# Second attention of a vision tower: heads in pairs on the halves of the array, fp32 scores in place of stacked high and low parts

## What was changed

Heads 2j and 2j+1 of the second attention become a pair. Their scores are plain fp32 matmuls straight from the turned queries and keys: head 2j lies on partitions 0 to 63, head 2j+1 on 64 to 127, and the matmuls of the two alternate, into two score banks. Their mixes write partitions 0 to 63 and 64 to 127 of one context bank, with 64 columns of values each, and alternate too; one copy on ACT takes both. The stacks, the functions that made the high and low parts, and their semaphores go. The transposed probabilities get four buffers in place of two, the values of both attentions two sets in place of one. All tables of places are new, the loads of weights on the SP queue are ordered by such a table as well, and the first attention's heads keep their instructions.

```diff
 
 AG, FG = AH // 2, FH // 2
 
-FD_OVER = 32
 
 
 LAST = IMAGES - 1
+BANKS_S, BANKS_T, BANKS_C, BANKS_Q = 2, 2, 2, 2
+PROBTS = 4
 PERIOD = 20
 
...
+PAIRED = ("score", "mix", "ctx_copy")
+HEADS_ON_PE = {
+    "a": {"turn_p": 2.362, "mix": 4.334, "score": 0.173},
+    "f": {"turn_p": 3.99, "mix": 3.998, "score": 0.684},
+}
...
 for n, head in enumerate(HEADS):
     head.n = n
+    head.first = head.att or head.i % 2 == 0
+    head.unit = HEADS[n - 1].unit + head.first if n else 0
 HEAD = {(head.kind, head.img, head.i): head for head in HEADS}
...
-def in_order(table, of, heads, once):
+def in_order(table, of, heads, heads_of, once):
 
     items = [(at, what, img, i) for img in range(IMAGES) for what, places in placed(img, table, of).items()
              for i, at in enumerate(places)]
-    items += [(head.at + lag, what, head.n, 0) for head in HEADS for what, lag in heads[head.att].items()]
+    for head in HEADS:
+        own = heads_of.get((head.kind, head.img), {})
+        for what, lag in heads.get(head.kind, {}).items():
+            if head.first or what not in PAIRED:
+                items.append((head.at + (own[what][head.i] if what in own else lag), what, head.n, 0))
     items += [(at, what, 0, i) for what, places in once.items() for i, at in enumerate(places)]
     return [item[1:] for item in sorted(items, key=lambda item: item[0])]
...
+def mixed(kind, img, i):
+
+    n = scored(kind, img, i)
+    return HEADS[n - 1].unit + 1 if n else 0
...
-        values_full = sb("values", [128, 2 * TILES * V_W + FD_OVER])
-        values = values_full[:, 0:2 * TILES * V_W].rearrange("p (n e) -> p n e", n=2)
-        v1, v2 = (values[0:ROWS, n, :].rearrange("p (t e) -> p t e", t=TILES) for n in range(2))
+        values = sb("values", [128, 4, TILES * V_W])
+        v1, v2 = ([values[0:ROWS, 2 * p + n, :].rearrange("p (t e) -> p t e", t=TILES) for p in range(2)]
+                  for n in range(2))
...
-        probt = [sb(f"probt{i}", [ROWS, TILES, COLS]) for i in range(2)]
+        probt = [sb(f"probt{i}", [ROWS, TILES, COLS]) for i in range(PROBTS)]
...
-        stack = [[sb(f"stack{i}{a}", [128, 3, COLS], F32R) for a in range(2)] for i in range(2)]
...
-        def context_of(n, rows):
-
-            return bank_c[n % 2][0:rows, 0:COLS]
+            eng.sem_inc(s_q_free[BANK_USE[use] % BANKS_Q], 1)
+
+        def context_of(unit, rows):
+
...
+            def bank_s_free(n):
+
+                user = HEADS[n - BANKS_S] if n >= BANKS_S else None
+                if user and user.att:
+                    pe.wait_ge(s_logit, attention_heads_before(user.n + 1))
+                elif user:
+                    pe.wait_ge(s_exp, user.n + 1)
+
             def score(n):
 
-                head, before = HEADS[n], HEADS[n - 2] if n >= 2 else None
-                if before and before.att:
-                    pe.wait_ge(s_logit, attention_heads_before(n - 1))
-                elif before:
-                    pe.wait_ge(s_exp, n - 1)
+                head = HEADS[n]
+                bank_s_free(n)
                 if head.att:
                     h = head.i
                     pe.wait_ge(s_qkt, ev(head.img, CHUNKS, chunk_of(h)))
                     turned_head = qkt_fourth[h // 4] if h % 4 == IN_GROUP else qkt[chunk_of(h) % 2]
                     q, k = turned_head[:, 0, :], turned_head[:, 1, :]
-                else:
-                    f = head.i
-                    pe.wait_ge(s_high, ev(head.img, FH, f))
-                    pe.wait_ge(s_low, ev(head.img, FH, f))
-                    by_dve = head.img == LAST
-                    pe.wait_ge(s_lowq[by_dve], low_queries(head.img, f, by_dve))
-                    st = stack[f // 2 % 2][f % 2]
+                    for r in range(TILES):
+                        ins = nc.tensor.matmul(bank_s[n % BANKS_S][0:ROWS, r * COLS:(r + 1) * COLS],
+                                               q[:, TILE_AT[r]], k, start=True, stop=True)
+                    ins.then_inc(s_score, 1)
+                    return
+
+                bank_s_free(n + 1)
+                pe.wait_ge(s_ft, ev(head.img, FH, head.i + 1))
+                qk = turned_qk[head.i // 2 % 2]
                 for r in range(TILES):
-                    o = bank_s[n % 2][0:ROWS, r * COLS:(r + 1) * COLS]
-                    if head.att:
-                        ins = nc.tensor.matmul(o, q[:, TILE_AT[r]], k, start=True, stop=True)
-                    else:
-
-                        nc.tensor.matmul(o, st[:, 0, TILE_AT[r]], st[:, 1, :], start=True, stop=False)
-                        ins = nc.tensor.matmul(o, st[:, 0, TILE_AT[r]], st[:, 2, :], start=False, stop=True)
-                ins.then_inc(s_score, 1)
+                    for a in range(2):
+                        rows = slice(a * FD, (a + 1) * FD)
+                        ins = nc.tensor.matmul(bank_s[(n + a) % BANKS_S][0:ROWS, r * COLS:(r + 1) * COLS],
+                                               qk[rows, 0, TILE_AT[r]], qk[rows, 1, :], start=True, stop=True)
+                        if r == 1:
+                            ins.then_inc(s_score, 1)
 
             def transpose_p(n):
 
                 pe.wait_ge(s_prob, n + 1)
-                after(pe, s_pte[n % 2], n // 2)
+                after(pe, s_pte, n + 1 - BANKS_T)
                 for kt_ in range(TILES):
                     for r in range(TILES):
                         ins = nc.tensor.transpose(
-                            bank_t[n % 2][0:ROWS, kt_ * COLS + r * ROWS:kt_ * COLS + (r + 1) * ROWS],
+                            bank_t[n % BANKS_T][0:ROWS, kt_ * COLS + r * ROWS:kt_ * COLS + (r + 1) * ROWS],
                             prob[n % 4][:, r, TILE_AT[kt_]], ident[0:ROWS, 0:ROWS])
                 ins.then_inc(s_pt, 1)
 
             def mix(n):
 
                 head = HEADS[n]
-                pe.wait_ge(s_pte[n % 2], n // 2 + 1)
-                after(pe, s_ctx, n - 1)
+                pe.wait_ge(s_pte, n + 1 if head.att else n + 2)
+                after(pe, s_ctx, head.unit + 1 - BANKS_C)
                 if head.att:
                     if head.i == 0:
                         for part in s_v1:
                             pe.wait_ge(part, ev(head.img, TILES, 1))
                     for kt_, keys in enumerate(KEYS):
-                        ins = nc.tensor.matmul(context_of(n, AD), v1[0:keys, kt_, head.i * AD:(head.i + 1) * AD],
-                                               probt[n % 2][0:keys, kt_, :], start=(kt_ == 0), stop=(kt_ == 1))
-                else:
-                    if head.i == 0:
-                        pe.wait_ge(s_v2, ev(head.img, 4, 3))
-                    for kt_, keys in enumerate(KEYS):
-                        first = ((TILES + kt_) * FH + head.i) * FD
-                        ins = nc.tensor.matmul(context_of(n, FD + FD_OVER),
-                                               values_full[0:keys, first:first + FD + FD_OVER],
-                                               probt[n % 2][0:keys, kt_, :], start=(kt_ == 0), stop=(kt_ == 1))
+                        ins = nc.tensor.matmul(context_of(head.unit, slice(0, AD)),
+                                               v1[head.img % 2][0:keys, kt_, head.i * AD:(head.i + 1) * AD],
+                                               probt[n % PROBTS][0:keys, kt_, :], start=(kt_ == 0), stop=(kt_ == 1))
+                    ins.then_inc(s_pv, 1)
+                    return
+
+                if head.i == 0:
+                    pe.wait_ge(s_v2, ev(head.img, 4, 3))
+                for kt_, keys in enumerate(KEYS):
+                    for a in range(2):
+                        f = head.i + a
+                        ins = nc.tensor.matmul(context_of(head.unit, slice(a * FD, (a + 1) * FD)),
+                                               v2[head.img % 2][0:keys, kt_, f * FD:(f + 1) * FD],
+                                               probt[(n + a) % PROBTS][0:keys, kt_, :],
+                                               start=(kt_ == 0), stop=(kt_ == 1))
                 ins.then_inc(s_pv, 1)
 
             for what, a, i in PE_ORDER:
...
             def turned(img, j):
 
-                use, last_user = (img, "ft", j), ev(img, FH, 2 * (j - 2) + 1)
+                use = (img, "ft", j)
                 q_full(act, use)
-                after(act, s_low, last_user)
-                if img == LAST:
-                    for by_dve in range(2):
-                        after(act, s_lowq[by_dve], min(last_user, low_queries(img, 2 * (j - 2) + 1, by_dve)))
+                after(act, s_score, scored("f", img, 2 * (j - 2) + 1))
...
             def pt_copy(n):
 
                 act.wait_ge(s_pt, n + 1)
-                after(act, s_pv, n - 1)
-                nc.scalar.activation(probt[n % 2][:, :, :].rearrange("p a n -> p (a n)"),
-                                     bank_t[n % 2][0:ROWS, 0:2 * COLS], ACT.Copy).then_inc(s_pte[n % 2], 1)
```

(244 more changed lines are left out.)

969 lines of the change are left out of this document (562 added, 407 removed).

## What the kernel has to compute

```python
def _L0_ffn_ref(x, qkv_w, qkv_b, q_norm_w, q_norm_b, k_norm_w, k_norm_b, wg_w, wg0_w, wg1_w, proj_w, proj_b):
    ...
    qkv = (x @ qkv_w + qkv_b).reshape(B, N, 3, H, HD)
    ...
    q = _layernorm(q, q_norm_w, q_norm_b)
    k = _layernorm(k, k_norm_w, k_norm_b)
    attn = jax.nn.softmax(jnp.einsum('bhqd,bhkd->bhqk', q * scale, k), axis=-1)
    o = jnp.einsum('bhqk,bhkd->bhqd', attn, v)
    o = jnp.transpose(o, (0, 2, 1, 3))
    ...
    o = (masked_gates[..., None] * o).reshape(B, N, H * HD)
    return o @ proj_w + proj_b
```

## The kernel as it stood

| what | value |
|---|---|
| time, median of 3 runs | 623.89 us (622.15 to 624.06) |
| the profiled execution | 621.85 us |
| span of its slowest core | 620.1 us (cores 616.0 to 620.1) |
| PE busy | 571.8 us (92%) |
| PE weight loads busy | 529.4 us (85%) |
| DVE busy | 464.3 us (75%) |
| ACT busy | 433.9 us (70%) |
| POOL busy | 368.8 us (59%) |
| chain that ended last | PE 65%, ACT 8%, DVE 8%, POOL 5% |

### Profiler output for the unedited kernel

The page is one execution under the profiler, slowest core; times in us unless marked ns, Lnnn a source line. Parts: engine busy times, 40 slices in busy tenths (PEclk is TensorE's granted clock), DMA queues, the critical chain, the costliest instruction groups (busy, mean ns, idle before and its releaser), DMA issues.

```text
span 620.1 us, 13169 instructions; the slowest of 8 cores (616.0 to 620.1 us)
## 1 busy us (share of the span) xinstructions
PE 571.8 (92%) x3894; PEld 529.4 (85%) x3894; DVE 464.3 (75%) x1493; ACT 433.9 (70%) x1296; POOL 368.8 (59%) x425
## 2 busy tenths in 40 slices
PE   8575889999999999999999999999999999987687
PEld 7465777988999999988999999998999899876577
DVE  1627477887878878887887778887878887888781
ACT  2335765877897688786878687778776888773383
POOL 4006435766776567565866577765757685767461
PEclk9777899999999999999999999999999999999687
DMA  8789230120004000300003000400000000000000
GB/s 151 142 127 243 41 78 2 32 47 2 2 1 88 1 3 1 68 21 1 2 23 66 1 2 2 88 1 2 1 12 2 2 1 2 10 3 10 1 2 11
DMA packets 26727, 20.01 MB, mean 32 GB/s; under 512 B 10694, under 2 KB 26075, under 8 KB 26465
## 3 DMA queue, kind: packets, MB, share of 16 engines
q1 hardware_dynamic: 26657, 19.17, 15.4%
HBM read 17.75 MB, written 1.41 MB: 31 GB/s over the span
## 4 chain that ended last, share of the span: by engine, by line
PE 65%; ACT 8%; DVE 8%; issue 5%; POOL 5%; SPq 5%; DMA 2%; DVEq 0%; ACTq 0%; POOLq 0%
PE bank_q L1043 14%; PE bank_c L1199 9%; PE bank_t L1177 7%; PE bank_q L1114 6%; PE bank_s L1164 5%; PE bank_c L1192 5%; PE bank_q L1021 4%; PE bank_q L1050 4%; PE bank_q L1132 4%; PE bank_s L1167 2%; PE bank_s L1168 2%; ACT prob L1303 2%; PE bank_q L1123 2%; POOL ss L1774 2%; ACT ximg L1339 2%
## 5 line engine op out<-in xcount | busy, mean ns | idle before, releaser
L1783 POOL TENSOR_TENSOR prob<-prob,rec 99x394 f32<-99x394 f32 x160 | 141.0, 885 | 91.2 <-DVE rec L1664 44.8
L1312 ACT ACTIVATE probt<-bank_t 99x396 f32<-99x396 f32 x160 | 78.1, 497 | 27.3 <-PE bank_t L1177 21.0
L1303 ACT ACTIVATE prob<-bank_s,negmax 99x197 f32<-99x197 f32 x192 | 79.4, 424 | 21.9 <-DVE negmax L1650 19.5
L1177 PEld LDWEIGHTS bank_t<-ident,prob 99*99 99x99 f32 x640 | 78.5, 172 | 10.1 <-POOL prob L1783 6.2
L1177 PE MATMUL bank_t<-ident,prob 99*99 99x99 f32 x640 | 83.2, 258 | 4.3 <-POOL prob L1783 4.3
L1199 PE MATMUL bank_c<-probt,values 98*96 98x198 f32 (+1 forms) x384 | 83.2, 343 | 2.3 <-ACT probt L1312 2.3
L1795 POOL TENSOR_TENSOR stack<-late,stack 64x198 fp32r<-64x198 f32 x84 | 51.8, 616 | 55.3 <-DVE stack L1548 50.0
L1774 POOL TENSOR_TENSOR ss<-ss,eps_pow 99x12 f32<-99x12 f32 x32 | 75.0, 2351 | 15.3 <-DVE ss L1561 15.1
L1798 POOL TENSOR_TENSOR stack<-late,stack 64x198 fp32r<-64x198 f32 x96 | 60.7, 632 | 22.5 <-DVE stack L1548 15.9
L1199 PEld LDWEIGHTS bank_c<-probt,values 98*96 98x96 f32 (+1 forms) x384 | 59.7, 169 | 7.5 <-ACT probt L1312 4.5
L1303 ACT ACTIVATE prob<-prob,negmax 99x197 f32<-99x197 f32 x128 | 57.3, 451 | 8.1 <-DVE negmax L1646 6.0
(11 more groups left out here) (152 smaller groups left out, 1537.3 us busy)
## 6 DMA issues: line engine op xcount, KB each, us to landing
ximg<-in_x SPq DMA_DIRECT2D x24, 196.0 KB, 4.0
ximg<-in_x SPq DMA_DIRECT2D x24, 189.0 KB, 4.9
qk<-in_L_ffn_qkv_w SPq DMA_DIRECT2D x1, 1152.0 KB, 10.1
dist<-dist_ext SPq DMA_DIRECT2D x7, 148.0 KB, 5.6
bqk<-in_L_ffn_qkv_b SPq DMA_DIRECT2D x1, 594.0 KB
out<-h1b SPq DMA_DIRECT2D x8, 74.2 KB
out<-h1b SPq DMA_DIRECT2D x8, 73.5 KB
dist<-in_L_tok_W SPq DMA_DIRECT2D x2, 288.0 KB, 4.0
```

The costliest lines, as they stand in the source:

```text
L1177: ins = nc.tensor.transpose(bank_t[n % 2][0:ROWS, kt_ * COLS + r * ROWS:kt_ * COLS + (r + 1) * ROWS], prob[n % 4][:, r, TILE_AT[kt_]], ide ...
L1303: ins = nc.scalar.activation(prob[n % 4][:, r, 0:SEQ], a, ACT.Exp, bias=negmax[n % 4][:, r:r + 1], accum_out=psumr[n % 4][:, r:r + 1])
L1312: nc.scalar.activation(probt[n % 2][:, :, :].rearrange("p a n -> p (a n)"), bank_t[n % 2][0:ROWS, 0:2 * COLS], ACT.Copy).then_inc(s_pte[n ...
L1783: nc.gpsimd.tensor_tensor(pr, pr, rec[n % 4][:, :].unsqueeze(2).to_broadcast([ROWS, TILES, SEQ]), ALU.mult).then_inc(s_prob, 1)
```

## Measured

Run time went down by 0.88%.

The changed kernel takes 617.77 us (median of 4 runs, 616.93 to 618.88) against 623.07 us for the kernel before beside it: a ratio of 0.9912, 95% interval 0.9885 to 0.9939. It is 5.3 us faster; the forecast was 27 us.

What follows compares the result with a forecast made beforehand. TensorE was taken as the bound in the middle of the span. Saving 35 us on 96 heads, less 12 for shape changes and 2 for waits, plus 6 in the last image, gave 27 us less: 597 us, range 576 to 620.

Steps and rivals of the forecast that it cites:

- changes between whole array and halves: On TensorE, each pair changes between whole array and halves four times, 192 in all, at 0.06 us each: 12 us added.
- scores fall from 0.37 to 0.34 us a head: On TensorE, a head's four fp32 score instructions, 0.68 us, halve to 0.34 us by overlap, against 0.37 us before.
- the halves overlap: On TensorE, both halves work at once, halving scores and mixes to 0.34 us each; 96 heads save 35 us.
- The strongest rival: On TensorE, halves don't overlap, 96 heads lose 30 us, 6 us return: about 648 us; chance of slower 0.12.
- The waits: At the score banks, pairs want both at once, which makes new waits: 2 us added.
- last image's relief from making high and low parts: In the last image, removed casts and low parts no longer stand between turned queries and scores: 6 us less.

## Afterwards

### Why the forecast of 597 us was wrong

The direction was right, the size was not: 27 us less was forecast and 5.3 us came (623.07 to 617.77 us).

In what follows the run is cut in three: the start, up to the first attention's output projection for the second image; the middle, five periods of the pipeline with 30 of the 48 pairs; and the end, from the same projection for the seventh image. Times of these parts are medians of the eight cores.

**Main cause: the halves have costs at their edges, about 32 us for 48 pairs, and 12 us had been allowed.** In the middle TensorE is busy 69 of 70 us, so its time is what counts. For a pair of heads there, by medians of start to start:

| per pair | before | on halves, with the edges | on the whole array in fp32 |
|---|---|---|---|
| scores | 0.74 us (fp32r, stacked) | 1.02 us | 1.34 us |
| mixes | 1.35 us | 0.99 us | 1.35 us |
| sum | 2.09 us | 2.01 us | 2.69 us |

With full overlap and no edges the eight instructions of a group would take 0.67 us. The edges, for scores: the instruction ahead is 0.09 us longer (a transpose 0.18 in place of 0.09), the second start of each half comes 0.08 us late (0.24 in place of 0.16), the last instruction takes another 0.09 us (0.26 in place of 0.17), and the first one behind the group 0.08 us more (a transpose 0.17 in place of 0.09). For mixes the second start is 0.05 us late and the rest is the same. That makes about 0.35 us for scores and 0.32 us for mixes, 0.67 us for a pair and 32 us for 48 pairs. The failed step is this term: the forecast had allowed 0.06 us for each of 192 changes between whole array and halves, 12 us, and said that no row priced it. The 20 us between the two are most of the 22 us by which the forecast was off. The Trainium skill, "TensorEngine Tiling (Array Packing)", Key Properties, says that changing the tiling mode drains the engine; by that rule, the trace agrees, and the price here is 0.09 us at each edge and 0.05 to 0.08 us more on the next instruction.

**The scores half of the change was a loss on TensorE.** The step "scores fall from 0.37 to 0.34 us a head" left the edges out: with them it is 0.51 us a head. With the pair's scores put back to eight fp32r instructions on the whole array the kernel took 604.32 us, 13.5 us less (it leaves out making the high and low parts); in the middle TensorE's time at work fell by 6.2 us, 0.21 us a pair. That is less than the 0.28 us of the table, a median; in some places the difference is only 0.10 to 0.12 us. The saving on TensorE comes from the mixes: the kernel before with only the mixes in pairs took 617.20 us, as much as the whole change, and TensorE's time at work fell by 10.0 us in the middle. The same work in the new order takes TensorE 2.0 us less: 322.3 us in the middle with the new order and fp32r scores, 324.3 us with the old order and mixes in pairs. So mixes -10.0, order -2.0 and scores +6.2 us make the 5.8 us by which the changed kernel's time at work fell there (334.3 to 328.5 us).

**That the halves overlap was right.** With the same pairs on the whole array the kernel took 636.39 us, 18.6 us more. The strongest rival, about 648 us for halves that don't overlap, was wrong: eight instructions take 0.82 to 0.85 us and not 1.34 us. The Trainium skill, "TensorEngine Tiling (Array Packing)", Theoretical Speedup, gives up to 2x for a dimension of at most 64; here a pair's scores gained 1.34 / 1.02 = 1.3x with the edges counted.

**The waits were too small in the sum.** 2 us was allowed. In the middle alone TensorE's idle time rose by 2.8 us (3.3 to 6.0 us), so of 5.8 us saved on TensorE only 2.9 us came out. Two lines of the waits view of PE for the whole span of the changed kernel (us in total, times, longest):

```profile
PE bank_t L1527 <- POOL prob L2108: 6.4, 10, 1.5
...
PE bank_s L1516 <- ACT prob L1655: 3.9, 7, 1.3
```

The second is a pair's scores waiting until exponentials have freed score banks, a wait of which the kernel before had 2.2 us in 2 times; of the 2.8 us in the middle it makes about 0.7 us, and the rest is spread over other waits. The kernel before with mixes alone in pairs shows the same: 4.4 us more were idle there, and of 10.0 us saved on TensorE 5.7 us came out. Another 2.2 us were lost at the start (132.2 to 134.4 us). With mixes alone in pairs and the old tables the start took 131.9 us, so the loss comes with the rest of the change, and no run took that apart.

**The end: near in size, by other terms.** 6 us was forecast for the last image's relief from making high and low parts, and the end fell by 5.0 us. The pairs' saving on TensorE is contained in that too, and the clock worked against it, so the agreement says little for the 6 us. What was missed is the clock. The changed kernel spends 30.7 us of the end at half clock (1.2 GHz), the kernel before 23.9 us. On the changed kernel's slowest core the clock fell at 580 us; in the 20 us before, TensorE was busy 15.74 us. With the last image's scores alone on the whole array, about 2 us more work, the time at half clock fell to 6.8 us and the kernel took 612.75 us, 5.0 us less than the change. Between cores of one run, 30.7 and 13.8 us at half clock went with ends of 143.8 and 138.4 us, so a microsecond at half clock costs about 0.32 us there. The 6.8 us more than before thus cost an estimated 2.2 us, and scores on halves in the last image cost 4.3 us of its length in all. Why the clock fell is not shown. The kernel before has nothing on halves and yet has 23.9 us at half clock, and when the program listed the heads of a pair one after the other, the cores of that one run had 13.7 to 37.5 us, so the shape alone does not decide it. The Trainium skill, "TensorE: Matmul & The Clock Gate", Part 1, describes the slow clock as the default that activity releases. That the clock rose in the end when the last image's scores got more work fits this; that it rose as well with fp32r scores, which are less work, does not follow from it.

The account in one line, from the cores' medians: +2.2 us at the start, -2.9 us in the middle (-5.8 at work, +2.8 idle), -5.0 us at the end, -5.7 us together against -5.3 us measured.

### What to carry to other kernels

Count for work on halves of the array not the overlap alone but also its edges: here each group of eight instructions gains at most 0.67 us over the same fp32 work on the whole array and gives 0.32 to 0.35 us back, so it has to replace something dearer than that. Price the two uses apart: the mixes, fp32 before and after, won 0.36 us a pair, and the scores, which were cheap fp32r before, lost 0.28 us. Look for the price on the neighbours as well: half of it stood on instructions outside the group. Look at the granted clock where an engine is not full, since there an edit can cost by the clock what it saves in work.

### What the runs showed of the hardware

- Two halves start 7 ns apart when the program alternates between them, and 13 ns apart when it lists four instructions of one half and then four of the other; eight scores take 0.85 us either way, and the semaphore step that the program has on the fourth instruction stands on one of the last two starts. The Trainium skill, "TensorE: Matmul & The Clock Gate", Part 3, The mechanism, says that matmuls start and end strictly in program order. By that rule the kernel that lists one half after the other would have lost most of the overlap; its 0.85 us don't show that, so for matmuls on different halves the measurement decides.
- Entering the halves costs 0.09 us on the instruction ahead and 0.08 us (row halves, the scores) or 0.05 us (column halves, the mixes) before the second start of each half. Leaving costs 0.09 us on the last instruction and 0.05 to 0.08 us on the first one behind. The 0.09 us are the same whether transposes, fp32 or fp32r work stands beside them.
- fp32 matmuls with 64 rows take the same 0.16 to 0.17 us per instruction as those with 128 rows.
- In the end of the run the granted clock did not follow the amount of work: with the scores as 128-row fp32r matmuls, less work for TensorE than on halves (0.74 against 1.02 us a pair), the time at half clock fell from 30.7 to 10.2 us, and with the last image's scores as 128-row fp32, more work, to 6.8 us. The kernel before, with no halves, had 23.9 us.
